# A load of x behind the low part that frees its place, and residual statistics one slot later, in an attention and experts block

### Which function is being tuned?

```python
def layernorm(x): return (x - mean(x)) / sqrt(var(x) + 1e-5)

x = x + layernorm(attention(layernorm(x), Wqk, Wv, Wo))     # 8 heads of 16
x = x + layernorm(experts(layernorm(x), gate, w1, b1, w2, b2))

def experts(h):
    ratio = mean|h[text]| / mean|h[vision]|                  # vision: the first 30% of tokens
    scores = softmax(concat(h, ratio) @ gate_w + gate_b)
    top_val, top_idx = top_k(scores, 2); top_val /= sum(top_val)
    # the two experts of a sequence are those of its first token
    return sum(top_val[..., i] * expert[top_idx[:, 0, i]](h) for i in 0, 1)
    # expert: act(h @ w1 + b1) @ w2 + b2, act = tanh, gelu or silu
```

### What does the change do?

The plan moves the residual statistics (`x1` and `x1_fin`, and with them the store of the residual, which stands one slot behind) from six to seven slots after the heads of their tile. In the first period the load of x tile t + 3 moves from the slot of the turn of tile t to the slot behind the low part of tile t, two slots later; the semaphore that it waits for is the same. In the later periods the loads of x stay in their slots.

```diff
 FIRST_BESIDE = beside_plan(front=turned_by_matmul((2, 5, 8, 11, 18, 21, 24, 27)), ...
-                           heads=(106, 112, 118, 124, 148, 152, 156, 160), hlags=(2, 3, 5, 6),
+                           heads=(106, 112, 118, 124, 148, 152, 156, 160), hlags=(2, 3, 5, 7),
 BESIDE = beside_plan(front=turned_by_dma((0, 3, 6, 9, 18, 21, 24, 27)), ...
-                     heads=(109, 115, 121, 127, 148, 152, 156, 160), hlags=(2, 3, 5, 6),
+                     heads=(109, 115, 121, 127, 148, 152, 156, 160), hlags=(2, 3, 5, 7),
...
             b, k, s = attention_slot(K)
             if b is not None:
-                if b and k in s.turn:
-                    if b >= 2:
-                        turn_x(b, s.turn[k])
+                if b >= 2 and k in s.turn:
+                    turn_x(b, s.turn[k])
                     if s.turn[k] + 3 < TT:
                         load_x(b, s.turn[k] + 3)
+                if b == 1 and s.low.get(k - 1, TT) + 3 < TT:
+                    load_x(b, s.low[k - 1] + 3)
                 if b and k == (8 if b == 1 else 2):
                     load_wqkv(b)
```

### What did one profiled run look like?

One profiled execution on the slowest core, in us unless ns is written; L12 is line 12 of the kernel. 1 busy time (PEld: TensorE's weight loads), 2 busy tenths in 40 slices (PEclk: granted clock), 3 DMA queues, 4 the chain that ended last, 5 costly groups with the idle time before them and its releaser, 6 DMA issues.

```text
span 2009.3 us, 26325 instructions
## 1 busy us (share of the span) xinstructions
PE 1915.8 (95%) x10472; PEld 805.7 (40%) x10472; DVE 968.4 (48%) x1474; ACT 712.2 (35%) x868; POOL 530.4 (26%) x606
## 2 busy tenths in 40 slices
PE   6798789999999899999999989999999999999998
PEld 4312445433334445433334444533333444444443
DVE  6765744565434754376533754376533661121122
ACT  4157622234454332314454423213455432311211
POOL 7668578200022631000011632000002341000023
PEclk8879899999999999999999999999999999999999
DMA  6765487512313885502122686612212573212323
GB/s 235 245 238 193 152 312 250 181 54 75 115 53 116 228 264 127 179 38 89 64 106 96 185 248 175 173 69 74 95 74 100 156 219 145 84 53 93 127 87 123
DMA packets 179750, 285.81 MB, mean 142 GB/s; under 512 B 95776, under 2 KB 133920, under 8 KB 171040
## 3 DMA queue, kind: packets, MB, share of 16 engines
q1 hardware_dynamic: 179616, 284.04, 43.3%
HBM read 181.10 MB, written 81.92 MB: 131 GB/s over the span
## 4 chain that ended last, share of the span: by engine, by line
PE 78%; DVE 6%; POOL 6%; DMA 4%; SPq 3%; issue 2%; ACT 1%; POOLq 0%; DVEq 0%; ACTq 0%
PE ps L1114 30%; PE ps L1125 27%; PE ps L987 6%; PE ps L885 4%; PE ps L973 4%; PE ps L935 3%; POOL xres L788 2%; PE ps L901 2%; PE ps L1029 1%; SPq L555 1%; DMA scr_w<-wso 1%; SPq L526 1%; DMA out<-zt 1%; DVE mpart L1460 1%; DMA xt<-xrow 1%
## 5 line engine op out<-in xcount | busy, mean ns | idle before, releaser
L1125 PE MATMUL ps<-wring,hid 128*128 128x512 f16 x3072 | 697.7, 381 | 8.4 <-DVE zt L1630 8.4
L1114 PE MATMUL ps<-ht,wring 128*128 128x512 f16 x3072 | 690.2, 380 | 2.4 <-DMA wring<-scr_w 2.4
L1125 PEld LDWEIGHTS ps<-wring,hid 128*128 128x128 f16 x3072 | 289.8, 98 | 404.1 <-issue 70.1
L1114 PEld LDWEIGHTS ps<-ht,wring 128*128 128x128 f16 x3072 | 294.1, 98 | 378.9 <-issue 46.6
L1238 ACT ACTIVATE p<-ps 128x1024 f32<-128x1024 f32 x256 | 259.0, 1024 | 343.1 <-PE ps L973 342.4
L1456 DVE TENSOR_REDUCE mpart<-ps 128x2 f32<-128x1024 f32 x218 | 262.6, 1224 | 184.9 <-PE ps L935 184.4
L1611 DVE TENSOR_TENSOR hid<-act,hid 128x512 f16<-128x512 f32 x128 | 92.6, 723 | 326.8 <-ACT hid L1300 326.7
L1299 ACT ACTIVATE act<-ps,b 128x512 f32<-128x512 f32 x128 | 87.7, 685 | 340.2 <-PE ps L1114 340.1
L776 POOL TENSOR_TENSOR vare_y<-mv_y,eps 128x1 f32<-128x1 f32 x32 | 7.4, 232 | 691.6 <-DVE mv_y L1401 691.6
L1630 DVE SCALAR_TENSOR_TENSOR zt<-ps,tvs,zt 128x512 f32<-128x512 f32 x128 | 95.1, 743 | 165.6 <-PE ps L1125 165.2
L987 PE MATMUL ps<-p,v 128*32 128x512 f32 x1024 | 144.8, 639 | 0.5 <-ACT p L1238 0.4
(11 more groups left out here) (153 smaller groups left out, 1558.7 us busy)
## 6 DMA issues: line engine op xcount, KB each, us to landing
wring<-scr_w SPq DMA_DIRECT2D x63, 1024.0 KB, 5.7
scr_w<-wso SPq DMA_DIRECT2D x36, 512.0 KB, 7.6
xa<-in_x SPq DMA_DIRECT2D x32, 512.0 KB, 5.5
xres<-in_x SPq DMA_DIRECT2D x32, 512.0 KB, 4.5
scr_x<-xres SPq DMA_DIRECT2D x32, 512.0 KB, 3.0
scr_z<-zt SPq DMA_DIRECT2D x32, 512.0 KB, 2.6
zt<-scr_z SPq DMA_DIRECT2D x32, 512.0 KB, 4.8
x1b<-scr_x SPq DMA_DIRECT2D x32, 512.0 KB, 4.7
```

Of the source, the lines that this page charges most:

```text
L1114: last = pe.matmul(dst, wring[:, slot, c, w, f % 2 * P:(f % 2 + 1) * P], ht[a][:, c, half * BANK:(half + 1) * BANK], start=third == 0 and ...
L1125: last = pe.matmul(dst, hid[a][:, c, t * P:(t + 1) * P], wring[:, 2 * dh:2 * dh + 2, c, w, :], start=c == 0 and i == 0, stop=c == DC - 1 a ...
```

### What were the times without the change?

| what | before |
| --- | --- |
| time, median of 3 runs | 2001.57 us (2000.01 to 2002.79) |
| time of the profiled execution | 2010.99 us |
| its span | 2009.3 us |
| TensorE busy in matmuls | 1915.8 us (95%) |
| VectorE busy | 968.4 us (48%) |
| ScalarE busy | 712.2 us (35%) |
| GpSimd busy | 530.4 us (26%) |

### Faster or slower?

The edit saved 0.77% of the run time.

The changed kernel took 1984.49 us (median of 4 runs, 1984.46 to 1988.28) against 2002.18 us for the kernel before (4 runs beside them, 2000.01 to 2004.73). The ratio is 0.9923 with a 95% interval of 0.9904 to 0.9942. That is faster, by less than 1% but clear of the noise: 17.7 us by the medians, 15.4 us by the ratio, and between 11.6 and 19.2 us by its interval. The profiled execution took 1988.28 us, with a span of 1986.6 us. The program has the same 26325 instructions.

The account below looks back on a forecast made before the run. The kernel was taken as bound by TensorE, busy 95% of the span, so only gaps could be won: 3.5 + 11 = 14.5 us off 2001.6, about 1987 us, range 1980 to 1999.

Parts of the forecast that it names:

- one slot later the sum is ready, and VectorE first takes the next tile's output: All periods: this was to remove VectorE's waits for GpSimd's residual sum, 40.0 us, 1.7 us each of 24 times.
- 11 us of the 17.7 that TensorE waits for VectorE: All periods: TensorE waits 8.4 us for weighted sum, 9.3 us for low part of heads; 11 us counted as gain.
- VectorE's 40 us taken as one: All periods: VectorE's waits for GpSimd's residual sum, given as 40.0 us, 1.7 us each of 24 times.
- 3.5 of TensorE's 5.4 us at a turn of x in the first period: First period: loading x two slots later lets a held save leave up to 15 us sooner, winning about 3.5 us.
- The rival, that the statistics' delay passes on to the hidden rows: Ends of three periods: TensorE waits some 3 us more each, gaps stay, about 2010 us; chance of slower 0.05.

Follow-up runs that it names:

- finish on GpSimd alone: Against the kernel before, only GpSimd's finish of the residual statistics moved from six to seven slots behind the heads, VectorE's part staying at six; 2005.12 us, ratio 1.0018.

### Why was the prediction right?

The prediction was 1987 us in a range of 1980 to 1999; the kernel took 1984.49 us. Its sum had two terms, 11 us for the residual statistics and 3.5 us for the load of x; both had the right order and nearly the right size. With the statistics moved alone the kernel gained 12.4 us by the ratio, with the load moved alone 3.8 us.

**The main cause: VectorE does the next tile's output while GpSimd makes the residual sum.** Before, in the last four tiles of a sequence VectorE came to the residual statistics 2.0 to 2.5 us before the sum was made, 9.0 us in all at the end of the first period, and the next tile's output, a weighted sum and a low part of the heads stood behind. One slot later the statistics fall into the slot of the next tile's output and behind it: the wait at that period's end fell to 2.2 us, that of the last tile, which has no next output ahead of it. With the statistics moved alone the kernel took 1988.66 us against 2001.37 (ratio 0.9938). With the whole change but the statistics ahead of the output in the same slot, VectorE waited 47.4 us over the span instead of 20.3, and the kernel took 1993.46 us instead of 1984.49; the second and third period kept 2.9 us of their gain of 9.5. So the order in the slot carries most of the gain, not the slot. VectorE works strictly in the order of its program, in which such a wait costs all that stands behind it. The Trainium skill (PSUM — Partial Sum Buffer, section "Engine vs sequencer instructions") states that the queues of ScalarE, VectorE and GpSimd are strict FIFO. The run with the swapped order agrees.

**Step "one slot later the sum is ready, and VectorE first takes the next tile's output": its second half did the work.** One slot later the sum was ready only where the next tile's output had been put ahead. With the slot but without that order VectorE waited no less than before (47.4 us, against 40.0). In the first four tiles of a sequence, where the output falls in another slot, its waits stayed (0.68, 0.68 and 2.12 us in the first period), and so did that of the last tile. That is why 20.3 us of the 40.0 are left.

**Step "11 us of the 17.7 that TensorE waits for VectorE": right in sum, wrong in make-up.** The prediction took TensorE's waits for the weighted sum (8.4 us) and the low part of the heads (9.3 us) as the source. At the ends of the three periods the wait for the low part of the heads fell from 7.8 us to none; the rest of the 9.3 us lay in the first stage, which the change does not touch. The wait for the weighted sum fell only from 8.4 to 7.6 us over the span: its longest, 2.0 us in each period, hangs on the last tile and stayed. Another 3.5 us came from TensorE's wait for the transposes of the hidden rows (4.8 to 1.3 us), which the prediction had left as it was; without them its 11 us would have been too many, so the near agreement is in part luck. In the second and third period, 9.5 us shorter together, these three waits fell by 5.2, 0.1 and 3.4 us, 8.7 us in all. The other profiles show 0.5 to 5.2 us of the wait for the transposes, so its share is not settled.

**VectorE's 40 us taken as one: a third of them was never on the path.** The prediction did not tell the tiles apart. Some 13 of the 40 us lie in the first four tiles of a sequence, and there TensorE does not wait: from 540 to 645 us of the kernel before it is busy throughout, and in the like stretches of the later periods no wait is seen. Moving the statistics of the last four tiles alone gave 1988.21 us, as much as moving all eight (1988.66 us); the move had left the waits of the first four as they were. In the last four the tiles come four slots apart, and there a wait of VectorE reaches TensorE.

**Step "3.5 of TensorE's 5.4 us at a turn of x in the first period": right.** With the whole change the wait is 2.5 us; with the load moved alone it is 1.4 us, and that kernel took 1998.60 us against 2001.37 (ratio 0.9981, interval up to 1.0000). The mechanism is a chain through three queues. The load of x stands in SyncE's queue before its place is free; the saves of split weights stand behind it; GpSimd's splits need the saved places, and x's statistics stand behind the splits. One save gone ahead of the load shortens the way from the load to TensorE's next turn from 288.31 - 267.97 = 20.3 us to 279.36 - 261.92 = 17.4 us. Of that, 1.9 us is the earlier issue of the next save and 1.0 us its shorter flight (11.35 to 10.37 us).

**The rival, that the statistics' delay passes on to the hidden rows: did not come.** TensorE's waits for their transposes were 1.3 us in all after the change, against 4.8 us before: the one slot was there to spare.

**What the spans hold beside the change.** The profiled spans differ by 22.7 us, and 9.5 us of these lie in the first stage (the attention of the first sequence alone), whose program is unchanged; there the mean granted clock was 0.86 before and 0.94 after. The three periods that follow gave 13.2 us, and 2.85 us more were lost again to a lower clock at the start of the first of them (0.81 over its first 56 matmuls, against 1.00).

### What carries over to other kernels?

In an engine that works in order, look for waits that are short each but stand ahead of work that is ready: here putting the ready work first paid, and the move by one slot took away the wait only where it landed behind such work. Count such a wait only where the bottleneck engine stands behind it; here TensorE never waited in the stretch of half of the tiles. A load that waits for its buffer to come free belongs behind that point in the issuing queue, since everything issued after it waits as well.

### What did the runs show of the hardware?

The first stage, the attention of the first sequence alone, has the same program in all seven kernels. The clock granted to TensorE in its first 237 us differed all the same between the profiled executions, and the end of that stage (marked by the first matmul for the order of the experts) moved with it:

| profile | mean granted clock, 0 to 237 us | end of the stage, us |
| --- | --- | --- |
| before | 0.86 | 247.0 |
| finish on GpSimd alone | 0.88 | 247.5 |
| statistics of the last four tiles | 0.90 | 244.1 |
| load of x alone | 0.91 | 244.5 |
| statistics alone | 0.94 | 238.0 |
| whole change | 0.94 | 237.5 |
| statistics ahead of the output | 0.95 | 236.8 |

These are means between the two levels, full speed (2.4 GHz) and half. The scatter is there within one kernel too: 27 executions of the kernel before had mean granted clocks of 0.980 to 0.990 over the whole span and took 1997.34 to 2013.23 us, the longest at 0.980. A difference of 10 us between two profiles is then by itself no sign of the change, and a stage that the change doesn't touch has to be taken out before spans are compared.
